# Reordering the instructions around the first expert tiles of a two-layer routed transformer kernel

## The edit

No instruction is added or removed. On VectorE, the index of the first five expert tiles (`rows_ahead`) and the first copy of weights (`copy_gu(0, 0)`) go ahead of `scale(10)` and `eps2(9)`, and `locate(2)` goes ahead of `hidden(0)`. On GpSimd, `scatter(5)` goes ahead of `load(3, 1)` and `scatter(7)` ahead of `load(4, 0)`. On ScalarE, `rows_of(0, 0)` goes ahead of `exponent(2)` and `rescale(10)`, and `weighed(6)`, `weighed(7)` and `weighed(8)` go some steps ahead. On TensorE, `turn(0, 0)` goes ahead of `route_rows(8)`, `turn_kept(9)` goes behind the first gate, and `rank(2)` goes ahead of the first `up`.

```diff
--- before.py
+++ after.py
@@ -836,15 +836,15 @@
                     residual(9)
                     stat2(9)
                     aggr2(9)
+                    rows_ahead()
+                    weights_in(dve)
+                    dve.wait_ge(p1d, of(NT - 1))
+                    copy_gu(0, 0)
                     scale(10)
                     eps2(9)
-                    rows_ahead()
                     norm2(9)
                     residual(10)
                     second_norm(10)
-                    weights_in(dve)
-                    dve.wait_ge(p1d, of(NT - 1))
-                    copy_gu(0, 0)
                     shifted(2)
                     norm2(10)
                     softmax(2)
@@ -852,8 +852,8 @@
                     targets(0, 0)
                     targets(1, 1)
                     copy_gu(1, 1)
+                    locate(2)
                     hidden(0)
-                    locate(2)
                     shifted(3)
                     copy_gu(2, 0)
                     targets(2, 0)
@@ -1148,12 +1148,13 @@
                     add_norm(9)
                     add_norm(10)
                     load(2, 0)
+                    scatter(5)
                     load(3, 1)
-                    scatter(5)
                     scatter(6)
+                    scatter(7)
                     load(4, 0)
                     put(0, 0)
-                    for t in range(7, NT):
+                    for t in range(8, NT):
                         scatter(t)
                     put(1, 1)
                     load(5, 1)
@@ -1394,31 +1395,31 @@
                     rescale(9)
                     logits_out(7)
                     rows_turned(8)
+                    rows_of(0, 0)
                     exponent(2)
                     logits_out(8)
                     rescale(10)
-                    rows_of(0, 0)
                     rows_turned(9)
                     weights_in(act)
                     silu(0, 0)
                     logits_out(9)
                     weighed(5)
+                    weighed(6)
                     rows_turned(10)
                     rows_of(1, 1)
                     copy_dn(0, 0)
-                    weighed(6)
                     silu(1, 1)
                     logits_out(10)
                     hid_turned(0)
+                    weighed(7)
                     exponent(3)
-                    weighed(7)
                     rows_of(2, 0)
                     copy_dn(1, 1)
                     silu(2, 0)
                     hid_turned(1)
+                    weighed(8)
                     copy_dn(2, 0)
                     rows_of(3, 1)
-                    weighed(8)
                     silu(3, 1)
                     weighed(9)
                     hid_turned(2)
@@ -1820,17 +1821,17 @@
                     project_out(10)
                     route_rows(7)
                     turn_kept(8)
+                    turn(0, 0)
                     route_rows(8)
-                    turn(0, 0)
-                    turn_kept(9)
                     pe.wait_ge(routed, 1)
                     weights_in(pe)
                     e = expert(0)
                     gate(0, 0, e)
+                    turn_kept(9)
+                    pe.wait_ge(oed, of(10))
+                    rank(2)
                     route_rows(9)
                     up(0, 0, e)
-                    pe.wait_ge(oed, of(10))
-                    rank(2)
                     turn_kept(10)
                     turn(1, 1)
                     e_last, e = e, expert(1)
```

## What the kernel has to compute

```python
h = _L0_tok_ref(x, W, b, cls_token, pos_enc)            # [32, 37, 256]
h = h + _L0_attn_ref(_layernorm(h, axis=-1), Wq, Wk, Wv, Wo)   # 16 heads of 16, causal
h = h + _L0_ffn_ref(_layernorm(h, axis=-1), gamma, beta, router_w, gate_up_w, down_w)
h = h + _L1_attn_ref(_layernorm(h, axis=-1), Wq, Wk, Wv, Wo, bo)
h = h + _L1_ffn_ref(_layernorm(h, axis=-1), Wr, router_bias, Wg, Wu, Wd, conv_w, conv_b)

def _L0_ffn_ref(x, ...):
    ...
    probs = clip(e / (sum(e) + ROUTER_EPS), ROUTER_EPS, 1.0)
    topk_p, topk_i = jax.lax.top_k(probs, TOP_K)          # 2 of 8 experts
    dense_gate = zeros((N, 8)).at[arange(N)[:, None], topk_i].add(topk_p)
    out = jnp.zeros_like(xf)
    for eid in range(N_EXPERTS):
        xe = xf * dense_gate[:, eid:eid + 1]
        gu = xe @ gate_up_w[eid].T
        gate, up = jnp.split(gu, 2, axis=-1)
        hidden = jax.nn.silu(gate) * up
        out = out + hidden @ down_w[eid].T
    return x + out.reshape(B, S, D)
```

## Baseline

| | us |
|---|---|
| time, median of 3 runs | 518.35 |
| time, lowest and highest | 516.05, 520.7 |
| time of the profiled execution | 519.23 |
| span of the profiled execution | 517.4 |
| TensorE busy (matmuls) | 460.2 |
| VectorE busy | 291.4 |
| ScalarE busy | 223.6 |
| GpSimd busy | 241.2 |
| share of the chain that ended last: TensorE | 73% |

### Its profile

One profiled execution on the slowest core, in us unless ns is written; L12 is line 12 of the kernel. 1 busy time (PEld: TensorE's weight loads), 2 busy tenths in 40 slices (PEclk: granted clock), 3 DMA queues, 4 the chain that ended last, 5 costly groups with the idle time before them and its releaser, 6 DMA issues.

```text
span 517.4 us, 11068 instructions
## 1 busy us (share of the span) xinstructions
PE 460.2 (89%) x3828; PEld 270.2 (52%) x3829; DVE 291.4 (56%) x906; ACT 223.6 (43%) x501; POOL 241.2 (47%) x356
## 2 busy tenths in 40 slices
PE   5899999998966996899999999179999999899997
PEld 4566666665653442344444444045667665466564
DVE  1345677768777476133333332246787778474753
ACT  0344545456531762233333333045655664435331
POOL 3021234444886576333333332373544348139894
PEclk9999999989865798799999999779999999899999
DMA  8755599950122122111111110320300000000000
GB/s 310 292 218 194 196 287 293 260 225 2 38 54 102 36 72 59 47 43 41 41 41 41 41 42 20 119 62 20 136 2 3 3 2 1 1 12 20 23 19 24
DMA packets 19956, 44.51 MB, mean 86 GB/s; under 512 B 4781, under 2 KB 8419, under 8 KB 18756
## 3 DMA queue, kind: packets, MB, share of 16 engines
q1 hardware_dynamic: 13924, 35.54, 21.1%
q0 software_dynamic: 5984, 8.34, 5.6%
HBM read 27.48 MB, written 16.42 MB: 85 GB/s over the span
## 4 chain that ended last, share of the span: by engine, by line
PE 73%; issue 7%; DVE 7%; POOL 5%; DMA 4%; ACT 3%; SPq 0%; POOLq 0%; DVEq 0%; ACTq 0%
PE psum L1742 14%; PE psum L1561 10%; PE psum L1885 7%; PE psum L1781 7%; PE psum L1540 6%; PE psum L1609 5%; PE psum L1648 4%; PE psum L1934 3%; POOL expert_inputs L1086 3%; PE psum L1620 3%; PE psum L1669 3%; PE psum L1767 2%; PE psum L1586 2%; DMA expert_inputs<-work,chosen_sb 2%; PE psum L1732 1%
## 5 line engine op out<-in xcount | busy, mean ns | idle before, releaser
L1742 PE MATMUL psum<-w_gu,work 128*64 x176 | 89.8, 635 | 3.3 <-ACT work L1335 2.3
L1742 PE MATMUL psum<-work 128*64 128x512 f32 x176 | 89.8, 635 | 0.0
L1561 PE MATMUL psum<-wqkv_sb,work 128*111 128x256 f32 (+1 forms) x176 | 70.0, 525 | 1.2 <-issue 0.6
L1034 POOL TENSOR_TENSOR work<-work 111x512 f32<-111x512 f32 x22 | 28.9, 1316 | 62.3 <-DVE work L529 39.1
L1113 POOL DMA_INDIRECT expert_outputs<-work,dst_u x22 | 27.3, 1240 | 63.5 <-DVE work L787 57.4
L1028 POOL TENSOR_TENSOR rstd<-veps,halfneg 111x2 f32<-111x2 f32 x22 | 16.5, 748 | 71.0 <-DVE veps L582 67.8
L1885 PE MATMUL psum<-w_gu 128*111 128x512 f32 x88 | 42.8, 609 | 1.4 <-ACT w_gu L1461 1.4
L1341 ACT ACTIVATE work<-psum 128x512 f32<-128x512 f32 x22 | 13.1, 596 | 70.1 <-PE psum L1767 70.0
L1781 PE MATMUL psum<-w_dn,work 128*64 x176 | 42.6, 385 | 0.8 <-ACT work L1341 0.8
L1742 PEld LDWEIGHTS psum<-w_gu,work 128*64 128x64 f32 x176 | 22.6, 143 | 39.2 <-issue 37.1
L1781 PE MATMUL psum<-work 128*64 128x256 f32 x176 | 42.6, 385 | 0.0
(11 more groups left out here) (190 smaller groups left out, 998.3 us busy)
## 6 DMA issues: line engine op xcount, KB each, us to landing
expert_inputs<-work SPq DMA_DIRECT2D x1, 9509.0 KB, 42.9
w_gu<-gate_up SPq DMA_DIRECT2D x9, 1024.0 KB, 5.8
w_dn<-down SPq DMA_DIRECT2D x9, 512.0 KB, 7.3
w_gu<-patches SPq DMA_DIRECT2D x11, 333.0 KB, 3.0
work<-expert_outputs SPq DMA_DIRECT2D x10, 224.0 KB, 2.8
wqkv_sb<-wqkv SPq DMA_DIRECT2D x2, 768.0 KB, 6.2
out<-w_gu SPq DMA_DIRECT2D x10, 111.0 KB
w_gu<-tok_w SPq DMA_DIRECT2D x2, 384.0 KB, 4.3
```

The source lines that it names most:

```text
L1034: P.tensor_tensor(cosd[s], cosd[s], sind[s], ALU.add).then_inc(rad, 1)
L1561: mm = T.matmul(b_[0:W, 0:w_], xnT[s][:, c * W:(c + 1) * W], wqkv_sb[:, c, o:o + w_], start=c == 0, stop=c == 1)
L1742: mm = T.matmul(b_[r0:r0 + SLOT, :], exT[s][:, c * ROWS + r0:c * ROWS + r0 + SLOT], w_, start=c == 0, stop=c == 1)
```

## On the chip

Run time went up by 0.67%.

Over 20 executions each, the changed kernel took 521.98 us (519.81 to 524.84) and the kernel before 518.91 us (516.05 to 524.53). The ratio is 1.0067, with a 95% interval of 1.0049 to 1.0085: 0.67% slower, about 3.5 us. The profiled execution took 521.58 us, its span is 519.8 us against 517.4.

A forecast was written before the change was run, and what follows sets the result against it. TensorE was taken to set the end from the first gate on, except in the hole before expert tile 5. Sum: 518.35 - 0.3 (scatters) - 0.8 (first gate) + 0.3 (given back) = 517.55 us, range 514.8 to 520.0.

The forecast's parts named there:

- The last scatter's start sets the hole, and the tile 9 scatters hang on the silu of expert tile 3: TensorE's 5.73 us idle before expert tile 5 follows the last scatter's start; tile 9's scaling stays behind that silu.
- the gain at the earlier scatters: GpSimd: token tile 5's scatters fill 4.22 us idle, tile 8 loses its 0.96 us wait; little reaches the end.
- unless TensorE itself comes earlier: Condition on the four scatters of tiles 9 and 10 gaining about 0.3 us and no more.
- TensorE comes 0.8 us earlier at the first gate: TensorE's 1.20 us wait for the copy of tile 0 shrinks, that copy no longer behind tile 10's rescaling; 0.8 us gained.
- Index and weights copy on VectorE were not on the path: VectorE's index and weights copy, moved by the change, were taken as off the path; no term in the sum.
- the way to end slower: Delayed scale(10), eps2(9) hold up tile 9's root before GpSimd's first load; half-clock ranks delay second gate another 1.5 us; about 520 us.
- I give back 0.3 us for turn_kept(9), rank(2) and the later exponent: Loss of 0.3 us: turn_kept(9) and rank(2) stand ahead of the first up, exponent(3) behind weighed(7).

## Afterwards

### Why the prediction was wrong

I forecast 517.55 us and a range up to 520.0. The kernel took 521.98 us, 0.67% slower than before.

**Main cause.** In the new order VectorE's choice of the last token tiles ends later relative to TensorE's second gate (the gate of expert tile 1); TensorE waits longer for it ahead of `rank(3)`, and its clock falls behind the wait. In the profiled execution the choice ended 1.02 us later, the wait grew from 0.55 to 1.57 us, and the group of matmuls behind it took 3.26 us, mostly at 1.2 GHz, instead of 1.87 us at 2.4 GHz. These 2.4 us were passed on by the silu of expert tile 3, the scaling of token tile 9, the last scatters (2.2 us later) and the load of expert tile 5 to the end, where the span is 2.4 us longer. The choice is late by 0.29 us for `exponent(3)`, moved behind `weighed(7)`, and by 0.71 us for VectorE instructions that ran into GpSimd's scatters and loads and took 0.67 and 0.59 us in place of 0.18 and 0.37.

What the timed kernels show is which parts of the change cost the time. With the exponent put back alone the kernel took 519.47 us, with VectorE's index and first weights copy put back alone 519.56 us, so each recovers about 2.4 of the 3.1 us between the medians, and both together recover no more (519.20 us). Moved into the kernel before, the exponent alone gave 0.998 of its time, the index and copy alone 1.000 and the two together 1.000. So some 2.6 us appear only where the two moves stand beside the rest of the change. That they arise in the way told above is read from the profiles.

The rest of the change costs something too. Four kernels that lacked one or both of the two moves (exponent back, index and copy back, both back, exponent and scatters back) had ratios of 1.0020 to 1.0025. Each of their intervals includes 1, but their 44 executions together have a mean of 519.55 us against 518.50 us before, 1.1 us more, give or take 0.7, and each of the four is 1.1 to 1.3 us above the mean of the kernel before as run beside it. All four have the new order on TensorE, the earlier `rows_of(0, 0)` and the earlier `locate(2)`. No run took these apart, and the cause of the 1.1 us stays open.

The profiles of all eleven kernels, sorted by the end of the choice. All times are us; the third column is what two instructions of the choice (lines 630 and 649) took on VectorE, and the fourth is from the second gate to the turn of expert tile 5, which waits for the gather:

| profiled kernel | choice ends after second gate | lines 630, 649 took | turn of tile 5 after second gate | mean time |
|---|---|---|---|---|
| exponent put back | 9.50 | 0.18, 0.37 | 33.13 | 519.6 |
| scatters (and exponent) put back | 9.68 | 0.18, 0.36 | 33.16 | 519.7 |
| before | 9.72 | 0.18, 0.37 | 33.23 | 518.5 |
| before, index moved | 9.78 | 0.18, 0.37 | 32.99 | 518.7 |
| before, index and exponent moved | 10.07 | 0.18, 0.37 | 33.32 | 518.6 |
| before, exponent moved | 10.08 | 0.18, 0.36 | 33.31 | 518.4 |
| index put back | 10.22 | 0.18, 0.36 | 33.24 | 519.6 |
| changed, wait filled with matmuls | 10.49 | 0.32, 0.58 | 34.90 | 522.7 |
| changed, rank(3) later | 10.64 | 0.28, 0.93 | 34.07 | 522.0 |
| changed | 10.74 | 0.67, 0.59 | 35.98 | 522.2 |
| index and exponent put back | 10.86 | 0.32, 0.92 | 36.02 | 519.4 |

In the four profiles in which VectorE ran into GpSimd the turn of tile 5 came 34.07 to 36.02 us after the second gate, in the other seven 32.99 to 33.32 us. A choice that was late without the meeting lost nothing here: it ended at 10.22 us with the index put back, behind a wait of 1.05 us, and the turn came after 33.24 us. The three kernels of 522 us are among the four. The fourth, with index and exponent put back, is not slow: its first gate came 1.2 us sooner after the last scatter of tile 4 than that of the changed kernel (12.89 us against 14.13), its second one 3.0 us sooner (21.4 against 24.4), and it lost 2.8 us of this again at the same place.

**What goes with the clock.** The mean granted clock over the executions was 0.9349 in the changed kernel (mean time 522.23 us) and 0.9401 before (518.50 us). Within the kernels timed here, an execution with a clock 0.010 lower took 3.0 us longer (slope over all executions, each kernel about its own mean). By that slope 1.6 of the 3.7 us between the means go with the lower clock, and 2.1 us are there at an equal clock. That is a correlation, not a cause taken apart: five spare matmuls in the wait kept the clock up in the profiled execution, but they ran 2.37 us and put `rank(3)` 0.7 us later, and the time stayed at 522.33 us with a mean clock of 0.9344. The Trainium skill, page "TensorE: Matmul & The Clock Gate", section "Part 1: The HAM clock gate (the "warmup" mystery)", states that the moment of a change of the clock differs between runs of one kernel. These runs are in line with it, as far as they show it: executions of the same changed kernel had mean clocks from 0.928 to 0.941 and times from 519.81 to 524.84 us.

Step by step:

- *"The last scatter's start sets the hole, and the tile 9 scatters hang on the silu of expert tile 3."* Right. The last scatter started 2.16 us later, the load of expert tile 5 2.65 us later (6.33 us after that scatter, 5.84 before), and the turn behind it 2.68 us later. That the gain at the earlier scatters would not reach the end held too: with the scatters' order put back, and the exponent with it, the kernel took 519.18 us, about as with the exponent alone put back (519.47). The condition "unless TensorE itself comes earlier" was where it turned, in the other direction.
- *"TensorE comes 0.8 us earlier at the first gate."* Missed. Counted from the last scatter of tile 4, the first gate came after 14.13 us in place of 13.78. The gain was there without the move on VectorE: with that put back it came after 11.44 us, with the exponent put back too after 12.89 us.
- *"Index and weights copy on VectorE were not on the path."* This failed first in time. They were not on the path where they stood, but the place they moved to is: `eps2(9)` behind them feeds the root of tile 9, and GpSimd runs that root ahead of the first load. The first load came 7.95 us after the scatter in place of 6.44. I had named this as the way to end slower. But at the second gate only 0.4 us was left of it (24.4 us after the scatter in place of 23.95), not the further 1.5 us that I gave to this way. With the exponent put back alone the first gate was as late (14.14 us), and the kernel took 519.47 us. So this step cost the forecast its gain of 0.8 us. It is one of the parts that the loss needs, but does not by itself make the kernel slow.
- *"I give back 0.3 us for turn_kept(9), rank(2) and the later exponent."* This is the step that cost most. The term measured 2.4 us in the profiled execution: the exponent came 0.82 us later, TensorE's wait ahead of `rank(3)` was 1.02 us longer, and the group behind it, at the lower clock, took 1.39 us more. I had left out that VectorE's choice was what TensorE waited for last there (0.55 us before), that it would meet GpSimd's scatters, and that the clock could fall behind a longer wait.

**What stays open.** No run took the meeting of VectorE and GpSimd away by itself, so that it causes the slow medians is read from the traces and not shown by an experiment. The table rests on one profiled execution of each kernel. In these eleven the last scatter of tile 4, ahead of which the change has no effect yet, started anywhere from 149.05 to 155.16 us, so their spans can't be compared, only stretches behind a common event. The 1.1 us of the rest of the change have no cause yet. And which part of the lower clock is cause and which is consequence was not separated.

### What to carry to other kernels

An idle stretch of an engine is free only if nothing behind it in that engine's order is awaited: before filling it, follow the first instruction that is pushed back to the engines that wait for it, here VectorE's epsilon, GpSimd's root, the first load. Where a chain of short VectorE instructions already ends last (here TensorE waited 0.55 us for it), look at which GpSimd instructions come to lie beside it: in the changed kernel's profile they lengthened it by 0.71 us, the late exponent by 0.29 us. And when reorderings are tried as a bundle, try the parts in both directions: here each of two parts cost nothing measurable in the old kernel and about 2.5 us in the new one.

### What the runs showed of the hardware

**A short VectorE instruction can take as long as the GpSimd instruction beside it.** Beside the two instructions of the choice, it is seen on VectorE's index, moved into the stretch where GpSimd multiplies and adds. Changed kernel, VectorE:

```profile
152.40 0.70 DVE L724 TENSOR_SCALAR index_sb<-index_sb 128x8 f32<-128x8 f32 x1
153.13 0.65 DVE L725 SCALAR_TENSOR_TENSOR index_sb<-index_sb 128x8 f32<-128x8 f32 x1
```

and GpSimd in the same stretch:

```profile
152.33 0.74 POOL L1055 TENSOR_TENSOR work<-work,late_sb 111x256 f32<-111x256 f32 x1
153.04 0.72 POOL L1061 TENSOR_TENSOR h<-h,work 111x256 f32<-111x256 f32 x1
```

The instruction of line 724 took 0.70 us and ended at 153.10, with GpSimd's of line 1055 (153.07); that of line 725 took 0.65 us and ended at 153.78, with line 1061 (153.76). In the kernel before, where GpSimd was idle, they took 0.15 and 0.17 us. The Trainium skill, page "SBUF — State Buffer", section "Who interferes with whom", states that some VectorE instructions share a pair of ports with GpSimd and that the one that comes second waits for the whole of the other. These rows agree. So the moved index took 3.9 us (149.88 to 153.78) where it had taken 2.16 us (154.20 to 156.36).

Not every instruction beside an indirect DMA of GpSimd is held up. In the kernel before, VectorE's line 630 began at 181.20, behind the start of this scatter, and took its 0.18 us:

```profile
181.08 1.35 POOL L1086 DMA_INDIRECT expert_inputs<-work,chosen_sb  x1 [0.30 <-issue]
```

In the changed kernel it began 0.66 us after the start of such a scatter and ended with it. What decides between the two was not tried.

**The first gather took longer beside a load of weights.** `project_out(10)` releases 1 MB of the second layer's attention weights. In the kernel before they were issued at 156.86, just ahead of the first gather at 157.10, and the gather was turned 5.1 us after its start. With VectorE's order put back in the changed kernel the gather was issued first, at 160.31 against 161.35, and it was turned 3.3 us after its start. With index and exponent both put back the two were issued together again (155.24 and 155.25), and it was turned 5.4 us after its start. Two windows of 1 us of the kernel before show the 16 DMA engines nearly full in that time (the last two columns are their busy share and GB/s). That the one delays the other is read from these rows; no run moved the load alone.

```profile
159.00:160.00 1.00, 0.55 (x4) 0.27 (x2) 0.63 (x1) 0.36 (x1) 0.97 (x2) 0.50 0.97 406
160.00:161.00 1.00, 0.64 (x4) 0.55 (x3) 1.00 (x2) 0.00 (x0) 1.00 (x1) 0.50 0.95 348
```
